# Two cross-attention layers: the product of probabilities and values in rounded high and low parts

## What was changed

The values are stored as high and low halves side by side (`vv`, 128 columns a head), and the probabilities as `p_hi` and `p_lo`. A head's product is two fp32r passes into a bank of its own, so four a pair; rows 0 to 63 of the bank collect the products with the values' high part, rows 64 to 127 those with the low part. ScalarE copies the low rows out, VectorE adds the high rows. ScalarE makes `p_hi`, GpSimd `p_lo`. `probs` has one buffer instead of two. The x split of a chunk is shared: ScalarE high parts 0 and 1, GpSimd high parts 2 and 3 and low part 3, VectorE low parts 0 to 2. The sums' bank is now a corner of a logits bank, and their product comes after the first half of the output projection. Keys and values are loaded by the sync queue instead of ScalarE's, with both heads in one transfer; the reciprocals are stored once, not four times, and `bc` has 3 buffers instead of 4.

```diff
-        v = sb("v", [P, INNER], F32)
+        vv = sb("vv", [P, H, 2, D], F32R)
-        probs = sb("probs", [P, 2, 2, Q], F32)
-        bc = sb("bc", [P, 4, Q], F32)
+        probs = sb("probs", [P, 2, Q], F32)
+        p_hi = sb("p_hi", [P, 2, Q], F32R)
+        p_lo = sb("p_lo", [P, 2, Q], F32R)
+        bc = sb("bc", [P, BBUF, Q], F32)
...
-        pv_ps, sum_ps = banks[6], banks[7]
+        pv_ps = [banks[6], banks[7]]
...
+        def sum_bank(n):
+            return lg_ps[0][0][:, P:P + 32]
...
@@ sync
+            def load_k(c, half, dst):
...
+                for k_d, rows, at in ((kh_d, slice(0, D), 0), (kl_d, low, D)):
+                    sp.dma_start(dst[at:at + rows.stop - rows.start, :, ms, :].rearrange("d h m t -> d h (m t)").bitcast(F32),
+                                 k_d[l, :, b, ms, :].rearrange("(h d) m t -> d h (m t)", h=2)[rows, :, :])\
+                      .then_inc(done[half], 16)
...
             def rows_of(n):
                 sp.wait_ge(rec_done, n + 1)
-                for r in range(4):
-                    sp.dma_start(rows_d[n % 2, :, r, :], rec[:, :]).then_inc(row_in, 16)
...
+                sp.dma_start(rows_d[n % 2, :, :], rec[:, :]).then_inc(row_in, 16)
...
             def spread(k):
...
+                need(sp, on_done, k - BBUF + 1)
+                sp.dma_start(bc[:, k % BBUF, :], rows_d[n % 2, 2 * i:2 * i + 2, :].unsqueeze(1).to_broadcast([2, D, Q]))\
+                  .then_inc(bc_in[k % BBUF], 16)
...
@@ tensor
             def logits_a(k):
...
+                if k > 2 and (k - 2) % 4 == 0:
+                    pe.wait_ge(rec_done, (k - 2) // 4)
...
             def probs_v(k):
                 c, i = k // PAIRS, k % PAIRS
...
-                pe.wait_ge(p_done, 2 * k + 2)
-                need(pe, oun_done, k)
-                for h in range(2):
-                    hd = 2 * i + h
-                    mm = pe.matmul(pv_ps[h * D:(h + 1) * D, :], v[:, hd * D:(hd + 1) * D], probs[:, k % 2, h, :],
-                                   start=True, stop=True)
+                need(pe, oun_done, 2 * k)
+                for n, (part, done) in enumerate(((p_hi, phi_done), (p_lo, plo_done))):
+                    for h in range(2):
+                        pe.wait_ge(done, 2 * k + h + 1)
+                        mm = pe.matmul(pv_ps[h][:, :], vv[:, 2 * i + h, :, :].rearrange("t s d -> t (s d)"), part[:, h, :],
+                                       start=(n == 0), stop=(n == 1))
                 mm.then_inc(pv_done, 1)
...
                 if ok(k - 1):
                     probs_v(k - 1)
-                    if k % 4 == 0:
-                        denominators(k // 4 - 1)
...
                     project_out(u, (0, 1))
+                if k > 0 and k <= LAST and k % 4 == 0:
+                    denominators(k // 4 - 1)
                 if ok(k + 1):
                     turn_maxima(k + 1)
...
@@ scalar
             def split_x(c):
                 need(act, q_done, PAIRS * c)
-                for t in range(XT):
+                for t in range(2 if c else XT):
...
             def exps(k):
-                need(act, pv_done, k - 1)
-                need(act, ds_done, 2 * k - 2)
+                need(act, ds_done, 2 * k)
+                need(act, plo_done, 2 * k)
                 for h in range(2):
                     act.wait_ge(lg_done, 2 * k + h + 1)
-                    nc.scalar.activation(probs[:, k % 2, h, :], lg_ps[k % 2][h][:, :], ACT.Exp).then_inc(p_done, 1)
+                    nc.scalar.activation(probs[:, h, :], lg_ps[k % 2][h][:, :], ACT.Exp).then_inc(p_done, 1)
+
+            def probs_high(k):
+                need(act, pv_done, k)
+                for h in range(2):
+                    act.wait_ge(p_done, 2 * k + h + 1)
+                    nc.scalar.copy(p_hi[:, h, :], probs[:, h, :]).then_inc(phi_done, 1)
 
             def copy_o(k):
...
-                nc.scalar.copy(o_f[:, k % OBUF, :], pv_ps[:, :]).then_inc(oun_done, 1)
+                for h in range(2):
+                    nc.scalar.copy(o_f[h * D:(h + 1) * D, k % OBUF, :], pv_ps[h][D:P, :]).then_inc(olo_done, 1)
...
                 if k >= 0 and k % PAIRS == 5 and k // PAIRS < TOTAL - 1:
                     split_x(k // PAIRS + 1)
+                if ok(k):
+                    probs_high(k)
                 if ok(k - 1):
                     copy_o(k - 1)
...
@@ vector
             def split_x(c):
-                for t in range(XT):
+                for t in range(3 if c else XT):
...
+            def join_o(k):
+                for h in range(2):
+                    rows = o_f[h * D:(h + 1) * D, k % OBUF, :]
+                    dve.wait_ge(olo_done, 2 * k + h + 1)
+                    nc.vector.tensor_tensor(rows, pv_ps[h][0:D, :], rows, ALU.add).then_inc(oun_done, 1)
...
+                if k > 0 and k <= LAST and k % 4 == 0:
+                    reciprocals(k // 4 - 1)
                 if ok(k):
                     sums(k)
-                if k > 0 and k <= LAST and k % 4 == 0:
-                    reciprocals(k // 4 - 1)
+                if ok(k - 1):
+                    join_o(k - 1)
...
+                if TAIL <= k - NORM < LAST:
+                    o_low(k - NORM)
...
@@ gpsimd
+            def split_x(c):
+                pool.wait_ge(q_done, PAIRS * c)
+                for t in range(2, XT):
+                    pool.wait_ge(x_in[t], 16 * (c + 1))
+                    nc.gpsimd.tensor_copy(x_hi[:, t, :], x_f[:, t, :]).then_inc(x_hi2_done, 1)
+                high_x(pool, c, 3)
+                nc.gpsimd.tensor_tensor(x_lo[:, 3, :], x_f[:, 3, :], x_hi[:, 3, :], ALU.subtract).then_inc(x_lo2_done, 1)
+
+            def probs_low(k):
+                need(pool, pv_done, k)
+                for h in range(2):
+                    pool.wait_ge(phi_done, 2 * k + h + 1)
+                    nc.gpsimd.tensor_tensor(p_lo[:, h, :], probs[:, h, :], p_hi[:, h, :], ALU.subtract).then_inc(plo_done, 1)
 
             for k in STEPS:
                 if ok(k - NORM):
                     normalise(k - NORM)
+                if k >= 0 and k % PAIRS == 5 and k // PAIRS < TOTAL - 1:
+                    split_x(k // PAIRS + 1)
+                if ok(k):
+                    probs_low(k)
+                if ok(k - NORM) and k - NORM < TAIL:
                     o_low(k - NORM)
```

More of the change, by code:

```diff
@@ L101, in two_cross_attentions @@
         stage = [o_f[:, 0:2, :], o_f[:, 2:4, :], res[:, 0:2, :], res[:, 2:4, :], o_f[:, 4:6, :]]
-        stage = [s.rearrange("p a b -> p (a b)") for s in stage] + [v[:, :]]
+        stage = [s.rearrange("p a b -> p (a b)") for s in stage] + [probs[:, :, :].rearrange("p a b -> p (a b)")]
         NST = len(stage)
@@ L105, in two_cross_attentions @@
         s_lo = [o_lo[:, 2 * i:2 * i + 2, :].rearrange("p a b -> p (a b)") for i in range(4)]
-        k_hi = [w_st[:, m, :, :].rearrange("p a n -> p (a n)") for m in range(WBUF)] + [k_st[:, 0, :]]
-        k_lo = [probs[:, m // 2, m % 2, :] for m in range(4)]
-        v_s = bc[:, 2:4, :]
+        k_hi = [w_st[:, m, :, :].rearrange("p a n -> p (a n)") for m in range(WBUF)] + [bc[:, 2, :]]
+        k_lo = [(p_hi, p_lo)[m // 2][:, m % 2, :] for m in range(4)]
+        v_s = o_hi[:, 0:4, :].rearrange("p a n -> p (a n)").rearrange("p (h s d) -> p h s d", s=2, d=D)
         ind = bc[:, 0:2, :].rearrange("p a n -> p (a n)")
@@ L117, in two_cross_attentions @@
         m_f = w_st[0:MR, 0, 0, :]
-        m_hi, m_lo = (k_st[0:MR, 1, i * P:(i + 1) * P].bitcast(F32R) for i in range(2))
+        m_hi, m_lo = (dsum[0:MR, i, :].bitcast(F32R) for i in range(2))
         g_f = res[:, :, :].rearrange("p a b -> p (a b)")
@@ L124, in two_cross_attentions @@
         g_lo = [wo_lo[:, 1, :, :, :].rearrange("p a b n -> p (a b n)"), o_lo[:, 4:8, :].rearrange("p a b -> p (a b)")]
-        g_out = [w_st[:, i, :, :].rearrange("p a n -> p (a n)") for i in range(3)]
+        g_out = [w_st[:, i, :, :].rearrange("p a n -> p (a n)") for i in range(2)]
+        g_v = o_lo[:, 2:4, :].rearrange("p a n -> p (a n)").rearrange("p (b h s d) -> p b h s d", b=B, s=2, d=D)
         banks = [ctx.enter_context(nc.psum_tensor(f"bank{i}", [P, 512], F32)) for i in range(8)]
@@ L149, in two_cross_attentions @@
         k_out = sem("k_out")
+        vhi_done = sem("vhi_done")
         v_done = sem("v_done")
+        v1_hi_done = sem("v1_hi_done")
         v_out = sem("v_out")
@@ L160, in two_cross_attentions @@
         x_lo_done = sem("x_lo_done")
+        x_hi2_done = sem("x_hi2_done")
+        x_lo2_done = sem("x_lo2_done")
         sup_in = [sem(f"sup_in{i}") for i in range(2)]
@@ L163, in two_cross_attentions @@
         kb_in = [sem(f"kb_in{i}") for i in range(2)]
+        ext_in = [sem(f"ext_in{i}") for i in range(2)]
         v_in = [sem(f"v_in{i}") for i in range(2)]
@@ L176, in two_cross_attentions @@
         p_done = sem("p_done")
+        phi_done = sem("phi_done")
+        plo_done = sem("plo_done")
         pv_done = sem("pv_done")
@@ L179, in two_cross_attentions @@
```

(141 more changed lines are left out.)

105 lines of the change are left out of this document (36 added, 69 removed).

## What the kernel has to compute

```
q = x @ Wq;  k = ctx @ Wk;  v = ctx @ Wv            # (2, 16 heads, tokens, 64)
logits = q k^T / 8 + col_bias                       # -20 on given tokens where a mask is 0
probs  = softmax(logits, axis=-1)                   # over the 128 context tokens
out    = (probs @ v) @ Wo + bo + x                  # the next layer's x
```

## The kernel as it stood

| | before |
|---|---|
| time, median of 3 | 1129.2 us (1126.67 to 1130.9) |
| the profiled execution | 1125.55 us, span 1123.7 us |
| granted TensorE clock, mean | 0.995 |
| TensorE busy, matmuls | 1097.1 us (98%) |
| VectorE busy | 722.9 us (64%) |
| ScalarE busy | 508.9 us (45%) |
| GpSimd busy | 350.6 us (31%) |
| chain that ended last | TensorE 90%, DMA 3% |
| idle of GpSimd before normalise (L1041), for `bc` | 523.9 us, 119 times |
| idle of ScalarE before the output copy (L738), "issue" | 27.9 us, 6 times |

### One profiled run, no edit

How to read it: one execution, slowest core, us unless ns; L and a number is a source line. 1 busy time by engine, 2 the same in 40 slices (tenths; PEclk the granted TensorE clock), 3 DMA queues, 4 the chain that set the end, 5 groups by cost and what they waited for, 6 DMA issues and landing times.

```text
span 1123.7 us, 16388 instructions
## 1 busy us (share of the span) xinstructions
PE 1097.1 (98%) x4960; PEld 789.8 (70%) x4960; DVE 722.9 (64%) x1223; ACT 508.9 (45%) x900; POOL 350.6 (31%) x269
## 2 busy tenths in 40 slices
PE   6999989999999999999999999999999999999998
PEld 6888866767667676766767667676676766767666
DVE  8766656756666666667675766657566666566552
ACT  5534444544444534445453644435444445344430
POOL 2000133333333333333333323333333333333343
PEclk9999999999999999999999999999999999999999
DMA  7966545362546345354646554352547344453522
GB/s 270 330 189 204 153 119 164 88 178 78 158 131 179 113 113 148 87 162 121 188 137 192 149 155 127 104 153 78 174 119 205 89 135 118 114 145 87 161 88 86
DMA packets 110357, 162.67 MB, mean 145 GB/s; under 512 B 34752, under 2 KB 51264, under 8 KB 109248
## 3 DMA queue, kind: packets, MB, share of 16 engines
q1 hardware_dynamic: 97248, 153.96, 47.3%
q10 hardware_dynamic: 12960, 7.63, 2.5%
q0 software_dynamic: 64, 0.03, 0.0%
HBM read 102.79 MB, written 24.71 MB: 113 GB/s over the span
## 4 chain that ended last, share of the span: by engine, by line
PE 90%; DMA 3%; SPq 2%; issue 1%; DVE 1%; POOL 1%; ACTq 0%; ACT 0%; POOLq 0%; DVEq 0%
PE bank L545 31%; PE bank L478 30%; PE bank L529 11%; PE bank L509 5%; PE bank L496 5%; PE bank L585 2%; PE bank L582 2%; PE bank L608 2%; PE bank L519 1%; DMA qa<-qa 1%; PE bank L537 1%; DMA o_f<-Wk 1%; DMA o_f<-Wv 1%; SPq L402 1%; POOL o_f L1041 0%
## 5 line engine op out<-in xcount | busy, mean ns | idle before, releaser
L665 ACT CAST qa<-bank 64x512 fp32r<-64x512 f32 x256 | 148.7, 581 | 475.1 <-PE bank L478 469.8
L1041 POOL TENSOR_TENSOR o_f<-o_f,bc 128x512 f32<-128x512 f32 x128 | 165.2, 1290 | 523.9 <-DMA bc<-rows_d 523.9
L887 DVE TRANSPOSE_TENSOR_REDUCE mred<-bank 128x16 f32<-128x512 f32 x256 | 167.7, 692 | 228.9 <-PE bank L496 228.9
L1046 POOL TENSOR_TENSOR o_lo<-o_f,o_hi 128x512 fp32r<-128x512 f32 x128 | 176.9, 1382 | 204.6 <-ACT o_hi L745 204.6
L545 PE MATMUL bank<-o_hi,wo_hi 128*128 128x512 f32 x512 | 224.6, 439 | 3.4 <-POOL o_lo L1046 2.3
L545 PE MATMUL bank<-o_lo,wo_hi 128*128 128x512 f32 x512 | 201.6, 394 | 0.0
L545 PE MATMUL bank<-o_hi,wo_lo 128*128 128x512 f32 x512 | 201.4, 393 | 0.0
L879 DVE TENSOR_TENSOR qb<-bank,qa 64x512 fp32r<-64x512 f32 x256 | 171.3, 669 | 8.8 <-ACT qa L665 4.3
L545 PEld LDWEIGHTS bank<-o_hi,wo_hi 128*128 128x128 f32 x512 | 96.7, 189 | 105.5 <-issue 70.6
L966 DVE TRANSPOSE_TENSOR_REDUCE dsum<-probs 128x16 f32<-128x512 f32 x256 | 164.2, 674 | 1.3 <-ACT probs L732 1.3
L732 ACT ACTIVATE probs<-bank 128x512 f32<-128x512 f32 x256 | 139.0, 595 | 13.0 <-PE bank L509 10.0
(11 more groups left out here) (118 smaller groups left out, 1084.4 us busy)
## 6 DMA issues: line engine op xcount, KB each, us to landing
bc<-rows_d SPq DMA_DIRECT2D x128, 256.0 KB
qa<-qa SPq DMA_DIRECT2D x128, 128.0 KB, 2.3
qb<-qa SPq DMA_DIRECT2D x128, 128.0 KB, 2.4
x_f<-x_d SPq DMA_DIRECT2D x36, 256.0 KB, 4.3
x_f<-xT SPq DMA_DIRECT2D x32, 256.0 KB, 4.2
res<-xT SPq DMA_DIRECT2D x32, 256.0 KB, 4.6
x_d<-res SPq DMA_DIRECT2D x32, 256.0 KB, 4.4
res<-x_d SPq DMA_DIRECT2D x28, 256.0 KB, 4.3
```

Source lines behind the costliest of these rows:

```text
L665: nc.scalar.copy(qa[0:D, buf, h, :], q_bank(k)[h * D:(h + 1) * D, :]).then_inc(qhi_done, 1)
L887: nc.vector.tensor_reduce(mred[:, buf, 16 * h:16 * h + 16], lg_ps[buf][h][:, :].rearrange("p (b q) -> p b q", q=32), AX_X, ALU.max, apply_ ...
L1041: nc.gpsimd.tensor_tensor(o_f[:, k % OBUF, :], o_f[:, k % OBUF, :], bc[:, k % 4, :], ALU.mult).then_inc(on_done, 1)
L1046: nc.gpsimd.tensor_tensor(o_lo[:, i, :], o_f[:, k % OBUF, :], o_hi[:, i, :], ALU.subtract).then_inc(o_done, 1)
```

## Measured

The edit cost 15.6% of the run time.

The changed kernel takes 1304.27 us at the median of 4 runs (1303.97 to 1308.31), the kernel before 1128.99 us. The ratio is 1.1562, 95% interval 1.153 to 1.1593: 175 us slower. The profiled execution took 1303.97 us, with a span of 1302.2 us.

A forecast was written before the change was run, and what follows sets the result against it. TensorE was taken to bound the kernel (busy 1097.1 of 1123.7 us). Sum: 1129 - 36 (product) - 5 (key loads) + 18 (x-split turns) + 4 (end) = 1110 us, with 1087 to 1136 in 8 of 10 cases.

The forecast's parts named there:

- The additions are off TensorE: VectorE's two joins, about 0.65 us a pair, and GpSimd's two low parts, about 1.28, have room in a plain step.
- The strongest way to the other side: GpSimd's lag delays the product 4 us a turn, VectorE's joins delay block maxima 0.1 us a step: 1165 worst, 1140 half.
- The term for the product: On TensorE, four rounded passes (0.92 us) replace the fp32 product (1.20 us): 0.28 us off each of 128 steps, about 36 us.
- The term for the turns: Every eighth step GpSimd's x split, held by VectorE's x_lo run, delays the query product: 1.2 us for 15 turns, 18 us.
- The 5 us for the key loads: Key loads leave ScalarE's queue, which stood still 27.9 us before its output copies, mostly off the path: 5 us saved.
- the 4 us at the end: At the kernel's end, the longer way from exponent to product adds 4 us.

## Review

### Why the prediction was wrong

The prediction was 1110 us with a range of 1087 to 1136; measured were 1304.27 us.

**The main cause, which the sum left out.** The diff also changed the shape of one transfer: the broadcast of the softmax reciprocals to 128 partitions went from a source of 8 rows with 16 copies each to one of 2 rows with 64 copies each. On two of 16 DMA engines (share 0.13, 49 GB/s, against 0.53 and 205 GB/s before) it holds those two for some 5.3 us in every step, and the other transfers of the queue landed behind it, in the order of their issue. By an estimate from these rates, with all other transfers spread evenly over the 16 engines, the two were loaded for 89% of the span; by the trace two or more DMA packets were in flight for 91% of the time between 200 and 1000 us. With that one transfer cut into two of 64 partitions each, so that 64 is the outermost dimension, the changed kernel took 1113.29 us; with four stored rows as the outermost dimension in place of two (share 0.26, 102 to 107 GB/s) 1146.78 us; with the new broadcast alone put into the kernel before, that kernel took 1258.41 us instead of 1127.49. The first shows that nothing else in the change is slow by more than it saves, the last that the broadcast needs nothing else of the change to cost 131 us.

**How it reached TensorE.** The copies of the query that the logits need landed 6.0 us after issue instead of 2.3, and the x tiles 9.1 instead of 4.3. TensorE waited 56.7 us for the copies, 28.4 us for GpSimd's share of the x split and 17.0 us for keys, whose loads the change had moved into this queue. Between the changed kernel and the one with the transfer cut in two, spans 1302.2 and 1109.8 us, TensorE's idle time differs by 117 us (166.3 against 49.1) and its busy time by 75 us (1135.9 against 1060.7). Most of the busy part is the same work at a lower clock: after an idle stretch of 3.09 us the granted clock was 0.50 (1.2 GHz), with matmuls 0.43 us apart instead of 0.23; the mean clock was 0.952 and 0.998. By the traces TensorE was busy at 0.50 for 105 us of the changed kernel and for 3 us of the other; at half speed that makes some 51 of the 75 us, an estimate. What the rest is was not taken apart.

**The step that failed.** "The additions are off TensorE. VectorE gains two joins ... GpSimd gains two low parts": the list of what the change adds counted engine work and, of the DMA side, only the key loads that leave ScalarE's queue. It put the reciprocals' way through memory at nothing, without a reason, though the diff showed a new shape there, and the kernel before showed GpSimd idle for 523.9 us waiting for exactly this transfer. The term that it left out is 191 us, what the changed kernel lost by that transfer against the same kernel with the transfer cut in two. That kernel's 1113.29 us lie inside the forecast range, so the sum served for the work that it counted. The strongest way to the other side was looked for in GpSimd's list (1140 to 1165 us). With the low parts moved to the front of that list the kernel took 1333.24 us, so their place in the list was not the cause.

**The term for the product was right.** 0.28 us a step, about 36 us in all, was forecast for four rounded passes in place of the fp32 product. In the kernel with the transfer cut in two, a step reads:

```profile
605.15 0.62 PE L587 MATMUL bank<-qb,kb 128*128 128x512 f32 x2
605.60 0.62 PE L609 MATMUL bank<-p_hi,vv 128*128 128x512 f32 x2
606.05 0.61 PE L609 MATMUL bank<-p_lo,vv 128*128 128x512 f32 x2
606.51 0.39 PE L625 MATMUL bank<-o_hi,wo_hi 128*128 128x512 f32 x1
606.74 0.39 PE L625 MATMUL bank<-o_hi,wo_lo 128*128 128x512 f32 x1
```

From the start of the last two logit products to the second output product it is 1.59 us, against 1.89 us before: 0.30 us saved. TensorE's busy time fell by 36.4 us, from 1097.1 to 1060.7; that the whole comes so close to the forecast's 36 is in part chance, as the change also moved the sums' product (13.1 us busy before, 9.7 in this kernel).

**The term for the turns had about the right size by luck.** 1.2 us at each of 15 x splits, 18 us, was put down to GpSimd's copies of x, at 1.28 us each, coming late. In the kernel with the transfer cut in two a copy took 0.62 us, and TensorE did not wait for them. It waited 11.7 us (10 times, at most 1.2 us) for VectorE's low parts of x, and 11.5 us (15 times) for VectorE's joins, ten of them 2.5 us behind a wait for the low parts. VectorE is late there: at one of these splits its three low parts took 4.63 us beside GpSimd's list instead of some 2.0 (three at 0.67 us), and TensorE's wait ended with them. The forecast had GpSimd held up by VectorE, and it was VectorE that was held. In all its idle time rose by 22.5 us, from 26.6 to 49.1; 36.4 less 22.5 is the 13.9 us by which the span is shorter. The 5 us for the key loads and the 4 us at the end were not taken apart by any run; no wait of TensorE for keys is left in this kernel, against 17.0 us with the transfer on two engines.

### What to carry to other kernels

Read every access pattern that a diff touches, not only its bytes: with a broadcast, the size of the outermost dimension decided here whether 256 KB ran at 49, 102 or 205 GB/s, and whether everything behind it in the queue landed late. A mean DMA share of 43% says nothing about two engines that by the estimate are loaded for 89% of the span; look at stretches of half a microsecond for a plateau at a small fraction of sixteen (0.13, 0.26), and at landing times that all grow together. Where the chain of waits names a lightly busy engine and "issue", look at what that engine waits for (GpSimd, 456.7 us for `bc`) before its list is rearranged.

### What the runs showed of the hardware that was not expected

VectorE and GpSimd slowed each other where VectorE subtracts two SBUF tiles (the on-chip memory of the engines). In the kernel with the transfer cut in two, at one x split (start us, length us, engine, line, op, count):

```profile
693.93 4.63 DVE L931 TENSOR_TENSOR x_lo<-x_f,x_hi 128x512 fp32r<-128x512 f32 x3
```

```profile
693.34 1.30 POOL L1132 TENSOR_TENSOR x_lo<-x_f,x_hi 128x512 fp32r<-128x512 f32 x1
694.59 3.42 POOL L1139 TENSOR_TENSOR p_lo<-probs,p_hi 128x512 fp32r<-128x512 f32 x2
697.97 1.74 POOL L1123 TENSOR_TENSOR o_lo<-o_f,o_hi 128x512 fp32r<-128x512 f32 x1
```

Three low parts of x took 4.63 us. The median of one in this run is 1.24 us, and 0.67 us in the kernel before (count: shortest/median/longest in ns, first this run, then before):

```profile
L931 DVE TENSOR_TENSOR x_lo<-x_f,x_hi x49: 669/1242/1778, 38.3 to 1006.2; 128x512 fp32r<-128x512 f32 x49
```

```profile
L872 DVE TENSOR_TENSOR x_lo<-x_f,x_hi x64: 668/672/692, 38.4 to 1012.7; 128x512 fp32r<-128x512 f32 x64
```

GpSimd's two took 3.42 us where they take 2.55 us in other steps. The kernel before had shown only GpSimd's side of it, one o_low at 3.10 us beside VectorE's run of 2.48 us. VectorE pays as well here, by a factor of 1.8 in the median. The Trainium skill, "GPSIMD Engine Reference", section "Specifications", names contention of GpSimd with VectorE instructions that have two SBUF inputs. These rows agree with it.

Which of the two pays seems to go by which is at work first. In the kernel before, GpSimd's o_low started 0.54 us after VectorE's run of four, and VectorE's subtractions stayed at 0.67 us; in this run GpSimd's list is already at work when VectorE comes, and a subtraction takes up to 1.78 us. No run tests this.
